# Expert loop of a mixture-of-experts layer: scaled rows stored to places of their own, and summed behind the loop

**Trace summary.** How to read it: one execution, slowest core, us unless ns; L and a number is a source line. 1 busy time by engine, 2 the same in 40 slices (tenths; PEclk the granted TensorE clock), 3 DMA queues, 4 the chain that set the end, 5 groups by cost and what they waited for, 6 DMA issues and landing times. The chain is left out here.

```text
span 3092.6 us, 53263 instructions
## 1 busy us (share of the span) xinstructions
PE 2447.3 (79%) x17192; PEld 2089.3 (68%) x17192; DVE 1922.6 (62%) x4066; ACT 1510.3 (49%) x2889; POOL 1368.8 (44%) x1316
## 2 busy tenths in 40 slices
PE   6976679656788887259999999999997748877873
PEld 5853468435777776248888888888886427777773
DVE  5544455544666665357886786885875526666664
ACT  4322233434555554137775775775773425555552
POOL 0000000374666666035553453553540756666664
PEclk9985589777999998579999999999998869999997
DMA  8562100125656564400000000000000236656664
GB/s 325 179 111 44 30 1 1 68 103 150 149 147 155 146 151 106 115 14 1 0 1 1 0 1 1 0 0 1 0 0 17 95 117 154 155 144 152 153 148 126
DMA packets 187826, 252.33 MB, mean 82 GB/s; under 512 B 50432, under 2 KB 136256, under 8 KB 187584
## 3 DMA queue, kind: packets, MB, share of 16 engines
q1 hardware_dynamic: 123200, 199.80, 21.7%
q0 software_dynamic: 64512, 50.96, 8.9%
HBM read 157.42 MB, written 118.23 MB: 89 GB/s over the span
## 5 line engine op out<-in xcount | busy, mean ns | idle before, releaser
L2131 DVE TENSOR_REDUCE att_bias<-low 128x1 f32<-128x1024 f32 x256 | 312.1, 1219 | 182.4 <-PE low L1917 182.4
L2058 ACT CAST att_turned_hi<-high 128x512 fp32r<-128x512 f32 x512 | 275.3, 589 | 255.9 <-PE high L1927 248.6
L1350 POOL DMA_INDIRECT moe_a_sum<-moe_a_e_y,moe_a_e_row x192 | 300.5, 1565 | 179.7 <-issue 160.0
L1350 POOL DMA_INDIRECT moe_b_sum<-moe_b_e_y,moe_b_e_row x192 | 299.8, 1561 | 179.5 <-issue 160.1
L2172 DVE TENSOR_TENSOR att_turned_lo<-high,att_turned_hi 128x512 fp32r<-128x512 f32 x512 | 327.1, 680 | 1.7 <-ACT att_turned_hi L2058 1.7
L2101 POOL TENSOR_TENSOR att_raw<-att_raw,att_cos 128x512 f32<-128x512 f32 x64 | 82.0, 1281 | 484.6 <-ACT att_raw L2033 484.6
L2037 ACT ACTIVATE att_probs<-low,att_bias 128x1024 f32<-128x1024 f32 x256 | 288.8, 1128 | 15.6 <-DVE att_bias L2131 15.6
L1927 PE MATMUL high<-ident,att_probs 128*128 128x128 f32 x2048 | 267.5, 274 | 0.1
L1927 PEld LDWEIGHTS high<-ident,att_probs 128*128 128x128 f32 x2048 | 237.0, 141 | 38.4 <-issue 4.1
L1938 PE MATMUL high<-att_turned_hi,mla_latent 128*128 128x512 f32 x512 | 217.5, 425 | 1.1 <-DVE att_turned_lo L2172 1.1
L1917 PE MATMUL low<-mla_keys_hi,att_query_hi 128*128 128x512 f32 x512 | 207.5, 405 | 9.3 <-POOL att_query_lo L2105 5.3
(11 more groups left out here) (446 smaller groups left out, 7354.4 us busy)
## 6 DMA issues: line engine op xcount, KB each, us to landing
slots_x<-zero SPq DMA_DIRECT2D x64, 390.0 KB, 4.7
moe_a_e_x<-slots_x SPq DMA_DIRECT2D x64, 390.0 KB
moe_b_e_x<-slots_x SPq DMA_DIRECT2D x64, 390.0 KB
moe_a_e_w<-in_l_gate_up SPq DMA_DIRECT2D x64, 368.0 KB, 4.1
moe_b_e_w<-in_l_gate_up SPq DMA_DIRECT2D x64, 368.0 KB, 4.1
moe_a_e_rows<-in_l_down SPq DMA_DIRECT2D x64, 128.0 KB, 2.0
moe_b_e_rows<-in_l_down SPq DMA_DIRECT2D x64, 128.0 KB, 2.0
moe_a_e_rows<-in_l_down SPq DMA_DIRECT2D x128, 48.0 KB, 1.8
```

Source lines behind the costliest of these rows:

```text
L1350: pool.indirect_dma_start(out=core.sums[name][par], out_offset=bass.IndirectOffsetOnAxis(ap=row[par][:, j:j + 1], axis=0), in_=y[par][:, j ...
L2058: act.copy(turned_hi[par][:, 4 * q:4 * q + 4, j * P:(j + 1) * P], B[4 + q][:, :].rearrange("p (c k) -> p c k", k=P)).then_inc(hi_done[q], 1)
L2131: dve.tensor_reduce(bias[:, j % 2:j % 2 + 1], core.scores[j % 2][:, :], AX, ALU.max, negate=True).then_inc(bias_done, 1)
```

**Starting point.**

| | before |
|---|---|
| median time | 3096.37 us (3095.93 to 3096.81) |
| profiled execution, its own time | 3094.53 us |
| span of its profile | 3092.6 us |
| granted TensorE clock, mean over the span | 0.888 |
| busy share of the span: TensorE / VectorE / ScalarE / POOL | 79% / 62% / 49% / 44% |
| moe_a: route, then expert loop | 575 to 738 us, 738 to 1245 us |
| moe_b: route, then expert loop, then combine | 2395 to 2558 us, 2558 to 3064 us, 3064 to 3093 us |
| DMA in moe_b's expert loop | 59% busy, 143 GB/s |

**Task.**

```python
x = x + 0.5 * _L0_ffn_ref(...)      # small mixture of experts, ffn_a
x = x + _L0_attn_ref(...)
x = x + 0.5 * _L0_ffn_ref(...)      # ffn_b
x = x + 0.5 * _L1_ffn_ref(...)      # moe_a
x = x + _L1_attn_ref(...)           # mla, att
x = x + 0.5 * _L1_ffn_ref(...)      # moe_b

def _L1_ffn_ref(...):
    scores = jax.nn.softmax(x @ gate_w.T, axis=-1)
    topk_w, topk_idx = jax.lax.top_k(scores, 6)
    topk_w = topk_w / (topk_w.sum(-1, keepdims=True) + 1e-20)
    ...
    buf = zeros((64, 384, 256)).at[expert, place].add(x[token])
    g = einsum('ecd,efd->ecf', buf, w_gate)
    u = einsum('ecd,efd->ecf', buf, w_up)
    eo = einsum('ecf,edf->ecd', silu(g) * u, w_down)
    gathered = eo[expert, place] * weight
    y = zeros_like(x).at[token].add(gathered)
    return y + shared_swiglu(...)
```

**Change tried.** POOL's indirect DMAs write instead of adding, each row to a place of its own, token x 6 + rank, in one HBM tensor `terms`. The route therefore writes this number into the row behind each token instead of the token number. POOL's cast of the down weights is moved one expert ahead and behind the stores. ScalarE turns the row numbers into integers, and the copies that held the shares back (`now`) are gone, since `sent` keeps those of all experts. The turned x is split in one instruction for both halves instead of two. The combine loads six terms for each token and adds them one after the other. Slots and terms are cleared ahead of each stage: the terms in `ffn_b`, both again in the attention.

```diff
-        self.sums = {n: [nc.dram_tensor(f"{n}_sum{i}", [TOKENS, D], F32).ap() for i in range(2)] for n in FIRST_ROW}
+        self.terms = nc.dram_tensor("terms", [TOKENS * K1, D], F32).ap()
...
+def clear_terms(core, sp):
+    view = core.terms.rearrange("(q p r) d -> q p r d", q=K1, p=P)
+    for q in range(K1):
+        sp.dma_start(view[q], core.zero[:, 0:1, 0:D].to_broadcast([P, TILES, D])).then_inc(core.cleared, 16)
...
             def split(e, par, nth):                                  # ScalarE
                 act.wait_ge(turned, e + 1)
-                for k in range(DK):
-                    act.copy(xt_hi[par][:, k, :], B[6 + k][:, 0:CAP]).then_inc(xt_hi_done, 1)
+                act.copy(xt_hi[par][:, :, :], turned_x).then_inc(xt_hi_done, 1)
...
             def output(e, par, nth):                                 # ScalarE
                 y_free(act, par, nth)
-                act.wait_ge(now_done, e + 1)
+                act.wait_ge(kept, e + 1)
+                act.copy(row[par][:, :], sent[:, at(e), :, 0].rearrange("p a j -> p (a j)"))
                 act.wait_ge(down_mm, e + 1)
                 for j in range(2):
-                    last = act.mul(y[par][:, j, :], B[3][:, j * D:(j + 1) * D], now[par][:, j, 1:2])
+                    last = act.mul(y[par][:, j, :], B[3][:, j * D:(j + 1) * D], sent[:, at(e), j, 1])
...
-                    pool.indirect_dma_start(out=core.sums[name][par],
+                    pool.indirect_dma_start(out=core.terms,
                                             out_offset=bass.IndirectOffsetOnAxis(ap=row[par][:, j:j + 1], axis=0),
-                                            in_=y[par][:, j, :], in_offset=None, bounds_check=TOKENS - 1,
-                                            oob_is_err=False, compute_op=ALU.add).then_inc(added[par], 16)
+                                            in_=y[par][:, j, :], in_offset=None, bounds_check=TOKENS * K1 - 1,
+                                            oob_is_err=False).then_inc(added[par], 16)
             def step(e, par, nth, last):                             # POOL
-                split_rows(e, par, nth)
                 if not first(e):
                     add(e - 1, 1 - par, previous(par, nth))
+                if last != 0:
+                    split_rows(e + 1, 1 - par, following(par, nth))
...
             def output(e, par, nth):                                 # VectorE
-                dve.tensor_scalar(row[par][:, :], now[par][:, :, 0], float(FIRST_ROW[name]), None, ALU.subtract)
-                dve.tensor_scalar(y[par][:, 2, :], B[4][:, 0:D], now[par][:, 2, 1:2], None, ALU.mult
+                dve.tensor_scalar(y[par][:, 2, :], B[4][:, 0:D], sent[:, at(e), 2, 1], None, ALU.mult
                                   ).then_inc(y_dve, 1)
...
             def step(e, par, nth, last):                             # VectorE
                 split_rows(e, par)
                 if not first(e):
                     output(e - 1, 1 - par, previous(par, nth))
-                if last != 0:
-                    dve.wait_ge(y_act, e + 1)
-                    dve.wait_ge(y_dve, e + 1)
-                    keep(e + 1, 1 - par)
...
+        view = core.terms.rearrange("(t p k) d -> p t k d", p=P, k=K1)
             for g in range(GROUPS):                                  # combine, SyncE
-                for i in range(2):
-                    sp.dma_start(part[i][:, rows(g), :], views[i][:, rows(g), :]).then_inc(loaded[g], 16)
+                sp.dma_start(part[g][:, :, :, :], view[:, rows(g), :, :]).then_inc(loaded[g], 16)
...
             for g in range(GROUPS):                                  # combine, VectorE
-                dve.wait_ge(loaded[g], 32)
-                s = Steps(dve, summed, 2 * g)
-                for i in range(2):
-                    s.then(dve.tensor_tensor(X[:, rows(g), :], X[:, rows(g), :], part[i][:, rows(g), :], ALU.add))
+                dve.wait_ge(loaded[g], 16)
+                s = Steps(dve, summed, K1 * g)
+                for k in range(K1):
+                    s.then(dve.tensor_tensor(X[:, rows(g), :], X[:, rows(g), :], part[g][:, :, k, :], ALU.add))
...
             sp.dma_start(sin[:, :], io["sin_q"]).then_inc(loaded, 16)   # attention, SyncE
+            clear_slots(core, sp)
+            clear_terms(core, sp)
```

More of the change, by code:

```diff
@@ L59 @@
 SHARED = [(0, 128), (128, 128), (256, 96)]
-FIRST_ROW = {"moe_a": 8192, "moe_b": 0}
 NH, NOPE, ROPE, RANK, VD = 16, 64, 64, 64, 64
@@ L279, in _ @@
             dve.memset(core.eps[:, 1:2], RMS_EPS)
+CLEARED = 16 * (E1 + K1)
 def clear_slots(core, sp):
@@ L378, in _ @@
                 clear_slots(core, sp)
+        else:
+            @block.sync
+            def _(sp):
+                clear_terms(core, sp)
         @block.tensor
@@ L884, in _, with big_moe_stage, big_moe_route @@
             dve.wait_ge(added, GROUPS)
-def big_moe_stage(core, name, absorbed=None, final=False):
-    big_moe_route(core, name)
+def big_moe_stage(core, name, cleared, absorbed=None, final=False):
+    big_moe_route(core, name, cleared)
     big_moe_experts(core, name)
     big_moe_combine(core, name, absorbed, final)
-def big_moe_route(core, name):
+def big_moe_route(core, name, cleared):
     nc, io, X, B = core.nc, core.io, core.X, core.bank
@@ L908, in big_moe_route @@
         iota = sb("iota", [P, E1])
-        token = sb("token", [P, TILES])
+        token = sb("token", [P, TILES, K1])
         earlier_f = sb("earlier_f", [P, P])
@@ L1051, in choose @@
                 s.then(dve.tensor_copy(out_rows[g % 2][:, :, :, AT],
-                                       token[:, GT * g:GT * g + GT].unsqueeze(2).to_broadcast([P, GT, K1])))
+                                       token[:, GT * g:GT * g + GT, :]))
                 assert s.n == FIRST
@@ L1083, in _ @@
             dve.tensor_copy(earlier[:, :], earlier_f[:, :]).then_inc(consts, 1)
-            dve.tensor_scalar(token[:, :], token[:, :], float(FIRST_ROW[name]), None, ALU.add)
             dve.wait_ge(carried, 1)
@@ L1101, in _ @@
         def _(pool):
-            pool.wait_ge(core.cleared, 16 * (E1 + 4))
+            pool.wait_ge(core.cleared, cleared)
             for g in range(GROUPS):
@@ L1149, in big_moe_experts @@
         y = two("y", [P, CT, D])
-        sent = two("sent", [P, CT, 2])
-        now = two("now", [P, CT, 2])
+        sent = sb("sent", [P, E1, CT, 2])
         row = two("row", [P, CT], U32)
@@ L1175, in big_moe_experts @@
         kept = sem("kept")
-        now_done = sem("now_done")
         added = [sem(f"added{i}") for i in range(2)]
@@ L1196, in big_moe_experts @@
         first = lambda e: isinstance(e, int) and e == 0
+        at = lambda e: bass.ds(e, 1)
+        turned_x = core.high[:, 1024:2048].rearrange("p (k c) -> p k c", k=DK)[:, :, 0:CAP]
         def y_free(eng, par, nth):
@@ L1366, in _ @@
             pool.wait_ge(zeroed, 1)
+            split_rows(0, 0, 1)
             over_steps(pool, step)
@@ L1374, in split @@
             def split(e, par):
[L1375 to L1381, removed]
+                dve.wait_ge(xt_hi_done, e + 1)
+                dve.tensor_tensor(xt_lo[par][:, :, :], turned_x, xt_hi[par][:, :, :].bitcast(F32), ALU.subtract
+                                  ).then_inc(xt_lo_done, 1)
+                dve.tensor_copy(sent[:, at(e), :, :].rearrange("p a j i -> p (a j) i"), x[par][:, :, AT:AT + 2]
+                                ).then_inc(kept, 1)
                 dve.wait_ge(w_hi_done, e + 1)
@@ L1406, in output @@
                 dve.wait_ge(down_mm, e + 1)
-                dve.tensor_scalar(row[par][:, :], now[par][:, :, 0], float(FIRST_ROW[name]), None, ALU.subtract)
-                dve.tensor_scalar(y[par][:, 2, :], B[4][:, 0:D], now[par][:, 2, 1:2], None, ALU.mult
+                dve.tensor_scalar(y[par][:, 2, :], B[4][:, 0:D], sent[:, at(e), 2, 1], None, ALU.mult
                                   ).then_inc(y_dve, 1)
-            def keep(e, par):
-                dve.tensor_copy(now[par][:, :, :], sent[par][:, :, :]).then_inc(now_done, 1)
             def step(e, par, nth, last):
@@ L1429, in _ @@
             split(0, 0)
-            dve.wait_ge(kept, 1)
-            keep(0, 0)
             over_steps(dve, step)
@@ L1522, in big_moe_combine @@
         sem = core.semaphores(ctx, f"{name}_c")
-        part = [sb(f"part{i}", [P, TILES, D]) for i in range(2)]
+        part = [sb(f"part{g}", [P, GT, K1, D]) for g in range(GROUPS)]
         loaded = [sem(f"loaded{g}") for g in range(GROUPS)]
@@ L1529, in big_moe_combine @@
         block = ctx.enter_context(nc.Block())
-        views = [s.rearrange("(t p) d -> p t d", p=P) for s in core.sums[name]]
+        view = core.terms.rearrange("(t p k) d -> p t k d", p=P, k=K1)
         rows = lambda g: slice(GT * g, GT * g + GT)
@@ L1542, in _ @@
                 for g in range(GROUPS):
-                    sp.wait_ge(summed, 2 * g + 2)
+                    sp.wait_ge(summed, K1 * g + K1)
```

(6 more changed lines are left out.)

**Outcome.** Faster: a run takes 6.1% less time than it did.

| | before | after |
|---|---|---|
| median time | 3096.37 us | 2906.86 us (2903.16 to 2910.57) |
| ratio | | 0.939, 95% interval 0.934 to 0.944 |
| profiled execution: span | 3092.6 us | 2901.4 us |
| granted TensorE clock, mean over the span | 0.888 | 0.898 |
| busy: TensorE / VectorE / ScalarE / POOL | 79% / 62% / 49% / 44% | 82% / 66% / 53% / 39% |

A forecast was written before the change was run, and what follows sets the result against it. The prediction took a ring between POOL and VectorE to bound the expert loop, with TensorE the limit once it broke. 3096 - 220 + 50 gave about 2926 us; it predicted 2925 us, between 2870 and 2990.

The forecast's parts named there:

- What bounds the loop: Expert loop: waits between POOL and VectorE, not one engine's work, set the time, 7.92 us per expert.
- The change moves the cast a step ahead, which breaks the ring: Expert loop: with the cast behind the previous expert's stores, VectorE no longer waits for it.
- The stores need 1.27 us each from one to the next: POOL in the expert loop: 3 x 1.27 + 1.18 = 5.0 us per expert, against 1.56 us for an add.
- TensorE becomes the limit, 6.2 us an expert: Expert loop after the change: TensorE's 6.17 us per expert exceeds POOL's 5.0 us; 6.2 us expected, some gaps left.
- 220 us gained in the loops: Both stages' expert loops: 128 experts x 1.72 us = 220 us removed.
- The combines, in which the terms of each token are summed, cost 50 us more: Behind each loop: six terms read in place of two sums, 12.6 MB for 4.2; 50 us for both stages.
- The forecast's own terms, 22 and 5 us: Combine behind each loop: some 22 us more for the reads, about 5 us for the last six adds.
- The clears of slots and terms run under the attention for nothing: Attention: the clears, 38 MB a second time, run there while DMA is idle.
- The strongest way to no gain: Expert loop: stores or loads don't follow, step near 7.6 us, dearer combine gives 3105 us; within 2% given 0.08.

**Why the time came out as predicted, and where the reason was wrong.**

The kernel became 189.5 us faster (3096.37 to 2906.86 us), where 171 us were forecast (2925 us). **The main cause is that POOL's indirect DMAs became cheaper when they stopped adding: 0.97 us of POOL in place of 1.55 us, three per expert, in a ring of waits that sets the step of the expert loop before and after.** With the adds put back alone in the changed kernel, it took 3130.7 us, 224 us more than the 2906.9 us of the changed one, and more than the kernel before (3096.0 us in the same comparison). The forecast gave another cause, so that its number came this near is in part luck.

- *What bounds the loop: a ring of POOL's cast of the down weights (`rows_hi`), VectorE's `rows_lo` (the weights less that cast) and `y` (the scaled rows), and POOL's three adds, 7.92 us an expert.* Right. In the kernel before with POOL's cast ordered truly ahead of the adds, the ring is gone, and the time fell to 2945.5 us (one run) with the adds as they were.
- *The change moves the cast a step ahead, which breaks the ring.* Wrong; this is the step that failed. POOL's sequence is cast 1, adds 0, cast 2, adds 1 both before and after: the code of a pass was turned round, and its border was shifted by the same amount. The kernel before with this move alone took 3098.3 us against 3096.0 us, no change. In the changed kernel VectorE still waits for the cast in 62 of 64 steps, and POOL for y.
- *The stores need 1.27 us each from one to the next, like the route's scatter.* Right: 0.97 us and 0.30 us.
- *TensorE becomes the limit, 6.2 us an expert.* The size is right by luck, and the reason is wrong. The step is 6.13 us because the old ring now has that length: 7.92 less 1.72 us for the three DMAs and 0.07 us for a copy that left VectorE. TensorE waits in each step, and with the cast ordered truly ahead of the stores the same work took 5.62 us an expert on average, and the kernel 2831.8 us. The two readings gave nearly the same number, so the measured time alone could not tell them apart.
- *220 us gained in the loops.* Measured 231 us (115.9 and 115.4).
- *The combines, in which the terms of each token are summed, cost 50 us more, most of it for the reads.* Measured 43 us: 18 in moe_a and 25 in moe_b. (The forecast's own terms, 22 and 5 us for each of the two, add up to 54.) In moe_b the 24 adds of VectorE run 30.19 us without a gap once the first quarter of the terms is there; the first quarter's later arrival is 5.5 us of the 25, and the other 19 are adds. In moe_a the adds end at 1173.0 us and don't set the end: TensorE waits until 1179.7 us for weights of the attention, which come in behind the terms. It starts on them 56.8 us after the last store's start, where it started 38.5 us after that of the last add.
- *The clears of slots and terms run under the attention for nothing.* Right: attention and route took 1261.4 us, against 1262.2.
- *The strongest way to no gain: loads and stores that don't follow the shorter step.* It did not come: DMA went from 143 to 186 GB/s in the loop.

The Trainium skill, DMA: Bandwidth & Descriptors, section SWDGE vs HWDGE vs iDMA, says that descriptors of DMAs issued from GpSimd are computed in software on its cores. The traces agree as far as they go: POOL is held 0.97 or 1.55 us for each such DMA. The shorter time goes with fewer packets, 27648 in place of 64512 for nearly the same bytes, and with the adds put back there are 64512 again. The 576 indirect DMAs of the changed kernel make 48 packets each on average. If each of the route's 192 scatters makes 48, they are 9216 of both numbers, and an add makes 144 packets, (64512 - 9216) / 384. That the packets are the reason for the time was not shown by itself.

**What to carry to other kernels.**

Before a moved instruction is credited with breaking a ring of waits, write out the engine's sequence over three passes, before and after: if it reads the same, nothing was moved. A ring shows in a trace where two engines each wait for the other in every step; its length is the sum of its members and of the gaps between them. As long as it stays the longest, a cheaper member shortens the step by just its saving, and another engine's lower bound near the new length doesn't show that the ring is gone. Writing terms apart and summing them later pays when the accumulating DMA sits in such a ring: 224 us gained for 43 us in the combines here. Taking the ring away by the order of POOL's work pays too: 151 us with the adds and no dearer combine (one run), and 75 us more on top of the stores.

**What the runs showed of the hardware that was not expected.**

An indirect DMA of 128 rows of 1 KB that adds holds POOL for 1.55 us; the same rows written take 0.97 us. By the packets of POOL's queue, 64512 and 27648, that is some 144 packets against 48.

VectorE's rows_lo (two inputs in SBUF) and POOL's cast slow each other where they overlap. Apart they take 0.69 and 0.63 us. With the cast ordered truly ahead of the stores they mostly meet: the median of rows_lo rose to 0.99 us and that of the cast to 1.11 us, and where a cast of 0.62 us ran within rows_lo, rows_lo took 1.43 us. The Trainium skill, SBUF — State Buffer, section Who interferes with whom, says that a VectorE instruction with two SBUF inputs contends with a GpSimd instruction that reads SBUF, as its second input comes through a shared read interface. The trace agrees that the two contend, and that the pair takes a little more than the sum of both (1.32 us): from the start of rows_lo at 2610.76 to the end of the cast at 2612.20 us are 1.44 us. The one that comes first does not run undisturbed: that rows_lo began 0.33 us before the cast, and still took 0.98 us.
